# A relational layer whose type-embedding tile becomes six added rows, multiplied by a one-hot matrix

### Which function is being tuned?

```python
def rgcn_conv(h, src, dst, edge_type, w_rel, w_root, bias):
    xw = jnp.einsum('nd,rde->rne', h, w_rel)      # 3 relations
    ...                                           # per-relation mean at dst
    return agg + h @ w_root + bias
h = jnp.concatenate([x, node_emb[node_type]], axis=-1)   # 768 + 128 features, 3 node types
h = jax.nn.relu(rgcn_conv(h, src, dst, edge_type, w_rel1, w_root1, b1))   # 896 -> 896
```

### What was edited?

In layer 1 the seventh weight tile now stands fifth in the order. It isn't multiplied with embeddings of 625 nodes: `types_product` multiplies the embedding table (38 columns: high and low parts at 0 to 5, and again at 32 to 37) with it, into one bank of its own. A new step `types` takes these rows out on ScalarE and subtracts on VectorE, in steps listed ahead of `relation` and `combine`; then one pass with the one-hot `nth` adds `types_rows` at the end of each group. The step `embed` keeps only a memset; `embed_operands` builds 38 rows instead of 3. Buffers, flags and bookkeeping around it are left out below.

```diff
+TYPE_ROWS = 38
+EMB_AT = 4
@@ rgcn_steps
             for r in range(R):
+                if i == 1:
+                    yield ("types", ("relation", i, c, r, w), w)
                 yield ("relation", i, c, r, w)
...
                 for f in range(w // 128):
+                    if i == 1:
+                        yield ("types", ("combine", i, c, f), 128)
                     yield ("combine", i, c, f)
+def feature_order(i):
+    k = list(range(RGCN_IN[i]))
+    return k if i > 1 else k[:EMB_AT] + [6] + k[EMB_AT:6]
@@ split_limit
+            if s[0] == "types":
+                used = first_tile[s[1]] + EMB_AT
+                return next((n for n in range(used, len(W)) if pair_before[n] is not None and pair_before[n] >= used),
+                            len(W))
@@ TensorE
+            def types_product(s, n, w):
+                q = acquire("types", s, banks=1)
+                pe.wait_ge(*at("embed operands"))
+                pe.wait_ge(*at("weights lo", n))
+                for b in range(2):
+                    last = mm(slot(q)[:TYPE_ROWS, :w], emh[:, :], pair(n, b), start=b == 0, stop=b == 1)
+                last.then_inc(*up("weights_used", "weights used", n))
+                G.same(("weights used", n), "filled", "types", s)
@@ relation, in the loop over blocks of two tiles
+                        if k0 == typed_k:
+                            types_product(s, first_tile[s] + k0, w)
+                            k0 += 1
+                            continue
...
+                            if typed_k and block_k[-1] == len(src) - 1:
+                                pe.wait_ge(*at("types lo", s))
+                                for t in range(ns):
+                                    m = rows_in(s, s0 + t)
+                                    last = mm(slot(qs[g])[:m, t * pitch:t * pitch + w],
+                                              nth[:, P * (s0 + t):P * (s0 + t) + m],
+                                              types_rows[:, typed_order[s] % 2, :w], start=False, stop=True,
+                                              skip_group_check=True)
@@ the step embed on TensorE
-                    for c in range(2):
-                        for a in range(2):
-                            last = mm(halves(q, TD)[:, c, :], emh[:, a, :], nth[:, HC * c:HC * c + HC],
-                                      start=a == 0, stop=a == 1)
@@ combine
+                        if i == 1 and k == EMB_AT:
+                            types_product(s, n, 128)
+                            continue
...
+                    if i == 1:
+                        pe.wait_ge(*at("types lo", s))
+                        for half in range(2):
+                            last = mm(halves(q, 128)[:, half, :], types_rows[:, typed_order[s] % 2, :128],
+                                      nth[:, HC * half:HC * half + HC], start=False, stop=True, skip_group_check=True)
@@ ScalarE, for the step types
+            def types_hi(s, w):
+                i = typed_order[s]
+                act.wait_ge(*at("filled", "types", s))
+                if i >= 2:
+                    act.wait_ge(*at("types used", i - 2))
+                A(types_rows[:, i % 2, :w], slot(fill_of["types", s])[:TYPE_ROWS, :w], ACT.Copy).then_inc(
+                    *up("types_hi", "types hi", s))
-                elif kind == "embed":
-                    A(h2(XA[:TD, 6, 0, :]), halves(fill_of[s], TD), ACT.Copy).then_inc(*up("embed_hi", "embed hi"))
@@ VectorE, for the step types
+            def types_low(s, w):
+                i = typed_order[s]
+                q = fill_of["types", s]
+                dve.wait_ge(*at("types hi", s))
+                low = types_rows[32:TYPE_ROWS, i % 2, :w]
+                minus_hi(low, slot(q)[32:TYPE_ROWS, :w], low).then_inc(*up("types_lo", "types lo", s))
+                G.same(("types lo", s), "free", q)
@@ VectorE, embed_operands
+                    for period in (32, R):
...
+                        V.tensor_scalar(beyond[:, :], rid[:, :], float(period), -float(period), ALU.is_ge,
+                                        ALU.mult).then_inc(*up("embed", "beyond", period))
...
+                        V.tensor_tensor(rid[:, :], rid[:, :], beyond[:, :], ALU.add).then_inc(
+                            *up("embed", "in quadrant", period))
+                    for c0 in (0, 32):
+                        V.tensor_copy(emh[:, c0:c0 + R], emf[:, :]).then_inc(*up("embed", "emb hi", c0))
...
+                    for c0 in (0, 32):
+                        minus_hi(emh[:, c0 + R:c0 + 2 * R], emf[:, :], emh[:, c0:c0 + R])
```

More of the change, by code:

```diff
@@ L487, in weight_tiles @@
             f0 = RGCN_CHUNKS[i][c][0]
-            tiles = [(I[f"rel_{i}"][r, 128 * k:128 * k + 128, f0:f0 + w], 128, w) for k in range(RGCN_IN[i])]
+            tiles = [(I[f"rel_{i}"][r, 128 * k:128 * k + 128, f0:f0 + w], 128, w) for k in feature_order(i)]
             begin(s, tiles)
@@ L493, in weight_tiles @@
             f0 = RGCN_CHUNKS[i][c][0] + 128 * f
-            out[s] = [(I[f"root_{i}"][128 * k:128 * k + 128, f0:f0 + 128], 128, 128) for k in range(RGCN_IN[i])]
+            out[s] = [(I[f"root_{i}"][128 * k:128 * k + 128, f0:f0 + 128], 128, 128) for k in feature_order(i)]
         if s[0] == "combine_rows":
@@ L578, in build @@
                  "bounds_step", "bounds", "count_rows", "edge_sums", "graph", "pool_const", "pool_step",
-                 "x_added", "embed", "embed_hi", "mean_step", "log_counts", "log_mask",
+                 "x_added", "embed", "types_hi", "types_lo", "mean_step", "log_counts", "log_mask",
                  "repeats", "repeat_step", "clones", "degree_rows", "stage_root", "stage_step",
@@ L742, in build @@
         ownf = sa("ownf", [P, NT], F32, 4 * NT)
-        nti = sb("nti", [R, N], I32, oprob)
-        ntf = sb("ntf", [R, N], F32, oprob + 2528)
-        nth = sb("nth", [R, NP], F32R, oprob + 2 * 2528)
+        nti = sb("nti", [TYPE_ROWS, N], I32, oprob)
+        ntf = sb("ntf", [TYPE_ROWS, N], F32, oprob + 2528)
+        nth = XA[:TYPE_ROWS, 6, 0, :]
         nodesf = sb("nodesf", [128, NP], F32, oprob + 3 * 2528)
         typed = sb("typed", [128, 2, NP], BF16, oprob + 4 * 2528)
[L749 to L752, removed]
+        oe = -(-(oprob + 4 * 2528 + 4 * NP) // 32) * 32
+        types_rows = sb("types_rows", [TYPE_ROWS, 2, WMAX], F32R, oe)
+        oe += 8 * WMAX
+        emf = sb("emf", [TD, R], F32, oe)
+        emh = sb("emh", [TD, TYPE_ROWS], F32R, oe + 32)
+        rid = sb("rid", [TYPE_ROWS, 1], F32, oe + 192)
+        rii = sb("rii", [TYPE_ROWS, 1], I32, oe + 224)
+        beyond = sb("beyond", [TYPE_ROWS, 1], F32, oe + 256)
+        assert oe + 288 <= oprob + 3 * tile_b + 2048
         assert base + oa <= nc.sbuf_usable_end, (base + oa, nc.sbuf_usable_end)
@@ L790, in source @@
                 return [(XA, k, 128) if k < 9 else (XB, k - 9, 128) for k in range(16)]
-            return [((XB if s[1] == 2 else XA), k, 128) for k in range(RGCN_IN[s[1]])]
+            return [((XB if s[1] == 2 else XA), k, 128) for k in feature_order(s[1])]
         def source_ready(s, k):
@@ L799, in source_ready @@
             if s[1] == 1:
-                return ("embed lo",) if k == 6 else ("input lo", 2, NT - 1)
+                return ("input lo", 2, NT - 1)
             c = next(c for c, (f0, w) in enumerate(RGCN_CHUNKS[s[1] - 1]) if f0 <= 128 * k < f0 + w)
@@ L861, in build @@
         combine_list = list(combine_order)
+        typed_order = {s: i for i, s in enumerate(x for x in STEPS if x[:2] in (("relation", 1), ("combine", 1)))}
         def agg_key(l, h, f):
@@ L917, in _ @@
                     k_to = len(src) - BY_ROWS if by_rows else k_to
-                    for k0 in range(k_from, k_to or len(src), 2):
+                    typed_k = EMB_AT if s[:2] == ("relation", 1) else None
+                    k0 = k_from
+                    while k0 < (k_to or len(src)):
+                        if k0 == typed_k:
+                            types_product(s, first_tile[s] + k0, w)
+                            k0 += 1
+                            continue
                         block_k = range(k0, min(k0 + 2, k_to or len(src)))
+                        k0 += 2
                         for g in mine:
                             s0, ns, pitch = gs[g]
-                            if k0 == 0:
+                            if block_k[0] == 0:
                                 qs.append(acquire("rows", s, g, banks=-(-ns * pitch // BANK)))
@@ L947, in _ @@
                                                   start=k == 0 and i == 0 and t * pitch % BANK == 0,
-                                                  stop=k == len(src) - 1 and i == 2, skip_group_check=True)
-                                if g == len(gs) - 1 and k < block_k[-1]:
+                                                  stop=k == len(src) - 1 and i == 2 and typed_k is None,
+                                                  skip_group_check=True)
```

(65 more changed lines are left out.)

### Where does the old version spend its time?

How to read it: one execution, slowest core, us unless ns; L and a number is a source line. 1 busy time by engine, 2 the same in 40 slices (tenths; PEclk the granted TensorE clock), 3 DMA queues, 4 the chain that set the end, 5 groups by cost and what they waited for, 6 DMA issues and landing times.

```text
span 1695.3 us, 27136 instructions
## 1 busy us (share of the span) xinstructions
PE 1512.1 (89%) x10185; PEld 1461.9 (86%) x10185; DVE 870.0 (51%) x2157; ACT 599.1 (35%) x1212; POOL 535.8 (32%) x653
## 2 busy tenths in 40 slices
PE   4978999998889999978899999999998999776797
PEld 3757988997789999978899999999997999776797
DVE  6787776316477753256623323142235743479833
ACT  3334544223344542132432232222222122268741
POOL 2235334232243331322223332323223242153322
PEclk9989999998989999987999999999998999999898
DMA  2222111122211111232111112112125232211122
GB/s 93 84 78 65 35 41 45 54 78 90 79 50 50 38 44 45 68 100 99 46 33 57 53 55 65 53 55 66 33 73 189 77 104 77 73 38 35 35 60 86
DMA packets 90859, 110.28 MB, mean 65 GB/s; under 512 B 9991, under 2 KB 80660, under 8 KB 90729
## 3 DMA queue, kind: packets, MB, share of 16 engines
q1 hardware_dynamic: 73714, 75.06, 15.3%
q10 hardware_dynamic: 17015, 33.48, 6.1%
HBM read 92.87 MB, written 11.78 MB: 62 GB/s over the span
## 4 chain that ended last, share of the span: by engine, by line
PE 61%; DVE 16%; issue 7%; ACT 6%; DMA 4%; POOL 4%; ACTq 1%; DVEq 1%; POOLq 0%
PE ps L945 34%; PE ps L1172 7%; PE ps L1060 6%; PE ps L1154 4%; DVE junk L2118 3%; DVE prob L2173 2%; PE ps L1216 2%; PE ps L1017 2%; DMA xl<-x_scratch 2%; PE ps L1193 2%; POOL pairs L1311 2%; PE ps L1077 1%; POOL prob L1352 1%; DMA x_first<-in_x 1%; DVE Hg L1756 1%
## 5 line engine op out<-in xcount | busy, mean ns | idle before, releaser
L1311 POOL TENSOR_TENSOR pairs<-stage,pairs 128x256 fp32r<-128x256 f32 (+2 forms) x472 | 374.4, 811 | 743.5 <-ACT pairs L1397 742.5
L945 PE MATMUL ps<-pairs,XB 128*125 128x256 f32 (+3 forms) x2760 | 390.3, 302 | 14.7 <-issue 6.2
L945 PEld LDWEIGHTS ps<-pairs,XB 128*125 128x125 f32 (+1 forms) x2760 | 379.8, 192 | 17.8 <-issue 8.0
L945 PE MATMUL ps<-pairs,XA 128*125 128x256 f32 (+4 forms) x2565 | 371.9, 306 | 15.0 <-POOL pairs L1311 4.9
L945 PEld LDWEIGHTS ps<-pairs,XA 128*125 128x125 f32 (+1 forms) x2565 | 364.8, 190 | 17.6 <-issue 7.0
L1397 ACT ACTIVATE pairs<-stage 128x256 fp32r<-128x256 f32 (+2 forms) x472 | 186.2, 420 | 497.2 <-PE ps L945 369.7
L1756 DVE TENSOR_TENSOR Hl<-ps,Hl 125x768 fp32r<-125x768 f32 (+3 forms) x57 | 43.6, 817 | 249.0 <-ACT Hl L1459 249.0
L1060 PE MATMUL ps<-AT,Hg 125*128 125x314 f32 (+1 forms) x1080 | 167.9, 316 | 3.8 <-DVE rl L2210 2.0
L1060 PEld LDWEIGHTS ps<-AT,Hg 125*128 125x128 f32 (+1 forms) x1080 | 162.7, 192 | 4.9 <-issue 2.7
L1352 POOL TENSOR_SCALAR prob<-prob,rden 125x625 f32<-125x625 f32 x80 | 82.1, 1026 | 200.3 <-DVE rden L2189 200.3
L1017 PE MATMUL ps<-ident,prob 125*125 125x125 f32 x475 | 77.6, 301 | 43.0 <-POOL prob L1352 24.2
(11 more groups left out here) (232 smaller groups left out, 1735.2 us busy)
## 6 DMA issues: line engine op xcount, KB each, us to landing
stage<-in_W SPq DMA_DIRECT2D x228, 128.0 KB, 2.3
stage<-in_rel SPq DMA_DIRECT2D x99, 192.0 KB, 2.4
stage<-in_root SPq DMA_DIRECT2D x91, 64.0 KB, 1.8
x_scratch<-xo ACTq DMA_DIRECT2D x15, 375.0 KB
xl<-x_scratch ACTq DMA_DIRECT2D x15, 375.0 KB
stage<-in_rel SPq DMA_DIRECT2D x42, 128.0 KB, 2.1
held_rows<-in_W ACTq DMA_DIRECT2D x12, 384.0 KB, 10.2
stage<-in_root SPq DMA_DIRECT2D x12, 192.0 KB, 2.4
```

Source lines behind the costliest of these rows:

```text
L945: last = mm(o, X[:rows, xi, a, P * (s0 + t):P * (s0 + t) + m], pair(n, b, w), start=k == 0 and i == 0 and t * pitch % BANK == 0, stop=k == ...
L1311: nc.gpsimd.tensor_tensor(pair(n, 1), staged(n), pair(n, 0).bitcast(F32), ALU.subtract).then_inc(*up("weights_lo", "weights lo", n))
```

### What were the times without the change?

| | value |
|---|---|
| time, median of 3 | 1698.25 us (1694.74 to 1699.58) |
| profiled execution, its own time | 1697.12 us |
| span of the profiled execution | 1695.3 us |
| mean granted clock, share of full speed | 0.959 |
| PE busy | 1512.1 us (89%) |
| DVE busy | 870.0 us (51%) |
| ACT busy | 599.1 us (35%) |
| POOL busy | 535.8 us (32%) |
| relational layer 1 in the trace | about 776 to 1044 us |

### Did it help?

New time over old: 1.0095, so slower.

The changed kernel takes 1713.71 us (median; 1711.82 to 1715.68), the kernel before 1698.91 us in the same session. The ratio is 1.0095, interval 1.0077 to 1.0112: slower by 15 to 16 us (14.8 between the medians, 0.95% by the ratio) where 6 us less was forecast.

A forecast was written before the change was run, and what follows sets the result against it. TensorE was taken to set the pace in relational layer 1. The terms -5.7 -2.9 -2.0 -1.1 +5.5 +0.4 sum to -5.8 us, giving 1692.4 us, range 1687 to 1699.

The forecast's parts named there:

- the second and third wide relation: Layer 1, second and third wide relations: 8 matmuls fewer at 0.178 us save 1.4 us in each, 2.9 us together.
- ends late: Layer 1: fewer matmuls save time unless the new chain (product, ScalarE copy, VectorE subtraction, one-hot pass) ends late.
- The other four lose: Combines after each chunk's first: ScalarE splits a tile awaiting a DMA before the rows; 0.9, 1.4, 1.4, 1.8 us lost, 5.5 together.
- Eight matmuls fewer at 0.95 us in each narrow relation: Six narrow relations of layer 1: 15 embedding matmuls become 2 products and 5 one-hot passes, at 0.119 us each; 5.7 us saved.
- The first combine of each chunk: Layer 1 combines: 42 matmuls become 36, two small products and two one-hot passes; about 0.4 us saved each, 1.1 for three.
- The first wide relation: Layer 1, first wide relation: also loses the embedding step and the wait behind its ScalarE copy, but rows come late; 2 us saved.
- VectorE's longer operand chain: VectorE, building operands: the longer chain delays the last normalised tile by about 0.4 us.
- The strongest way to end slower: ScalarE's wait for a DMA ahead of the rows also holds up nine relations, each 1.5 us longer; time near 1706 us.

### Why was the prediction wrong?

**The main cause is VectorE's list of steps, and the prediction doesn't have it.** It took 2.9 us off the second and third wide relation for their saved matmuls; they took 10.1 us more (29.75 and 27.35 us against 23.63 and 23.41). The new step that takes out the embedding rows stands ahead of the relation. Behind it VectorE has about 12 us of counting for this relation's mean, which TensorE needs right after the relation. VectorE works through its list in order, so it idled for 16.85 us until TensorE had finished four weight tiles and the product, and TensorE then idled for 7.14 and 4.78 us waiting for the counts, where it had idled 1.81 and 1.60 us before. With only the counting put back ahead of the rows the kernel took 1702.6 us against 1713.7, and the layer 10.2 us less. The Trainium skill, in "TensorE: Matmul & The Clock Gate", under "Architectural detail: the array is 16× 32×32, not 1× 128×128", calls the queues of ScalarE and VectorE strictly first in, first out. The trace agrees: with the counting put back, VectorE started it 1.3 us after TensorE's previous transposes began, so by an estimate from that about 14 of the 16.85 us were idle with work at hand. The forecast named the danger that the new chain "ends late", but asked only what the new step waits for and not what waits behind it.

From the start of the second wide relation to the next layer the forecast comes to 4.2 us less, and 17.5 us more was measured. Of the 21.7 us between them 13.0 lie in these two relations, 4.3 in the six narrow ones and 4.4 in the combines.

**The clock made the idle time dearer.** Following the idle 7.14 us the granted clock was 0.62 over 4 us, mostly the lower level (1.2 of 2.4 GHz), and 25 transposes took 4.60 us against 3.48 before. After the longest wait in a combine (1.40 us, and 1.38 us shortly ahead of it) the clock was 0.84 and 60 matmuls took 10.51 us against 8.98.

**"The other four lose" was right in its mechanism.** These are the combine steps that follow another one in their chunk. ScalarE splits one tile that is still being loaded before it takes out the rows of a combine. The forecast had 0.9, 1.4, 1.4 and 1.8 us for these combines; from the start of one set of relation sums to the start of the next the time grew by 1.4, 1.7, 1.8 and 2.2 us, 7.1 in all against 5.5. TensorE resumed 5.13 us into the step, as before and as forecast. With two tiles fewer split ahead of the rows the waits were gone and the layer took about 5.5 us less. Each of the four was still 0.70 us longer than before, and 0.30 us with the operands filled up to 128 rows, so 0.40 us of it is the next item's.

**Eight matmuls fewer at 0.95 us in each narrow relation failed in its price.** The forecast took the one-hot pass, a matmul over 38 rows, at the price of its neighbours over 128 rows. A narrow relation came down by 0.19 to 0.30 us only, from 12.44 to 12.14 or 12.25. A pass of 256 columns behind another pass costs 0.117 us, as forecast; what the forecast put at nothing is the change between 38 and 128 rows, about 0.19 us each time, of which a narrow relation has four. At such a change the weight load starts only with its matmul; among matmuls of 128 rows it starts 0.12 us earlier. With both order faults away (VectorE counts first, ScalarE splits two tiles fewer ahead of a combine's rows) the kernel of 38 rows took 1696.7 us, no different from before (ratio 0.9992, 0.9975 to 1.0010). Behind the first relation, the changes of shape and what the combines cost besides took as much as the saved matmuls gave. With the operands filled up with zeros to 128 rows as well it took 1684.8 us, and a narrow relation 11.48 us: 0.96 us saved, the 0.95 of the forecast. The Trainium skill, in "TensorEngine Tiling (Array Packing)", under "Key Properties", says that a change of the tiling mode drains TensorE. The runs fit this, with 0.19 us a change; that the 38 rows are run in another mode was not seen directly.

**The first combine of each chunk** was to keep about 0.4 us. It took 6.06 to 6.09 us against 6.09 to 6.16 before, so nearly nothing was kept; with 128 rows it took 5.76 to 5.80. The same price was wrong here.

**The first wide relation** was to give 2 us. From its second part, which waits for the last normalised tile, to the next relation it took 21.38 us against 23.62 before, 2.2 less. Another 1.1 us came ahead of that, where the same 48 matmuls ran at a granted clock of 0.84 and not 0.75; the forecast had no such term, and the change isn't shown to be its cause. **VectorE's longer operand chain** was to cost 0.4 us, a figure that no row showed. From the last transposes of x to the second part it took 4.32 us against 4.31 before, so no cost is seen.

**"The strongest way to end slower"** named ScalarE's wait for a DMA in the nine relations. That didn't happen in the narrow ones, where the passes waited for nothing; in the first wide one they waited 0.60 us, and there for VectorE, which first finished counting (798.2 us) while ScalarE was done at 797.1. The slower outcome came by a path that the forecast hadn't listed, which is why its range, 1687 to 1699 us, missed 1713.7.

### What carries over to other kernels?

Where every engine walks one list of steps, a new step has two prices: what it waits for, and all that stands behind it in each engine's list. Read that list at the new place and ask for each item when its user needs it. And price a new matmul by its shape among its neighbours: a short contraction between full ones can cost more than zeros that fill it up to 128 rows, and the price goes by how often the shape changes, not by how many short matmuls stand in a row.

### What did the runs show of the hardware?

- A change between matmuls of 38 and of 128 contraction rows cost about 0.19 us each time, whether one, two or four 38-row passes stood in a group; inside a group of four they followed each other at 0.117 us, the pace of their neighbours. At the change the weight load did not start ahead of its matmul.
- Filling the 38-row passes up with zeros to 128 rows took 0.66 to 0.78 us off a relation of 12.2 us, and 8.85 us off the layer from its second relation on. Two passes of 314 columns took 0.28 against 0.48 us up to the next matmul's start.
- The number of columns of the stationary operand, 38 or 128, made no difference to the pace of the products (0.24 us for two of 256 columns in both).
